# Attention and token-shift FFN on eight cores: half-tile LayerNorm statistics, 128-row bias matmuls, and groups moved to other steps

## The edit

The statistics of a LayerNorm tile become two list items, one for each half of 512 columns, and the aggregate a third. For the second LayerNorm each half stands two steps behind the O group that it reads, the aggregate two steps behind the first half, and it is put between VectorE's two row copies of a step. The first LayerNorm of the second sequence is split in the same way in window 0. The reciprocal and the product for the softmax's sum, `alpha`, are split too. The bias matmul that starts each V and O group reads 128 rows instead of 3: `ones3` whole, and `bias3` with zeros in the other rows. R, F and G groups and `mixr` move by two steps in most windows (by four in window 4, by one in window 7), the Q groups by two, and in window 4 four of block five's eight Q groups go from steps 56 to 59 to steps 32 to 35. A transposed load of `hT` in window 4 goes from step 8 to 12.

```diff
@@ window_groups
+    between = {i: [] for i in range(64)}
+    def mid(i, *item):
+        between[i].append(item)
         for t in range(16):
-            put(3 * t + 2, "ln1", 16 + t)
-            put(3 * t + 4, "norm", "ln1", 16 + t)
+            put(3 * t + 4, "stat", "ln1", 16 + t, 0)
+            put(3 * t + 5, "stat", "ln1", 16 + t, 1)
+            mid(3 * t + 6, "ln1", 16 + t)
+            put(3 * t + 6, "norm", "ln1", 16 + t)
             if t + 6 < 16:
-                put(3 * t + 4, "xl", 22 + t)
+                put(3 * t + 6, "xl", 22 + t)
     if w > 0:
-        post_groups(put, w - 1, 2 if w == 4 else 0)
+        post_groups(put, mid, w - 1, {4: 6, 7: 0}.get(w, 2))
         if w < 7 and w != 4:
             for d in range(8):
-                put(54 + d, "grp", "Q", w + 1, d, 0)
+                put(56 + d, "grp", "Q", w + 1, d, 0)
...
-            put(8, "hT", 1, 1, 1, w)
+            put(12, "hT", 1, 1, 1, w)
...
             for d in range(8):
-                put(56 + d, "grp", "Q", 5, d, 0)
+                put(32 + d if d < 4 else 56 + d, "grp", "Q", 5, d, 0)
...
         for lt in range(4):
-            put(56 + lt, "xload", w, lt)
+            put((60 if w == 4 else 58) + lt, "xload", w, lt)
@@ post_groups
-    put(1, "alpha", w)
+    put(1, "recip", w)
+    mid(2, "alpha", w)
...
             put(10 + 2 * lt + half, "grp", "O", w, half, lt)
-        put(12 + 2 * lt, "ln2", w, lt)
-        put(14 + 2 * lt, "norm", "ln2", w, lt)
+            put(12 + 2 * lt + half, "stat", "ln2", w, lt, half)
+        mid(14 + 2 * lt, "ln2", w, lt)
+        put(15 + 2 * lt, "norm", "ln2", w, lt)
     turn = {0: 20, 1: 20, 3: 24}.get(w, 18)
     for lt in range(4):
-        put(max(turn, 15 + 2 * lt), "mixk", w, lt)
-    if w == 6:
-        late = -1
+        put(max(turn, (18, 20, 20, 21)[lt]), "mixk", w, lt)
@@ build_order
             while pend:
                 order.append(("ev",) + pend.pop(0))
+            for item in between[i]:
+                order.append(item)
             order.append(("rowb", p, mh))
@@ tensor
-                    e.matmul(po, ones3[0:3, :], bias3[0:3, bc:bc + 512], start=True, stop=False)
+                    e.matmul(po, ones3[:, :], bias3[:, bc:bc + 512], start=True, stop=False)
@@ vector
+            elif kind == "stat":
+                tile, half = item[1:-1], item[-1]
...
+                    if w < 7 or lt < 3:
+                        e.wait_ge(s_oa, 8 * w + 2 * lt + half + 1)
+                    else:
+                        e.wait_ge(*ev(gno[("O", w, half, lt)]))
+                    src = xr_[lt]
+                if n >= 4 and half == 0:
+                    e.wait_ge(s_norm, n - 3)
+                e.bn_stats(st[:, j * 12 + 6 * half:j * 12 + 6 * half + 6],
+                           src[:, half * 512:(half + 1) * 512]).then_inc(s_bn, 1)
             elif kind in ("ln1", "ln2"):
...
-                    if w < 7 or lt < 3:
-                        e.wait_ge(s_oa, 8 * w + 2 * lt + 2)
...
-                e.bn_stats(st[:, j * 12:j * 12 + 6], src[:, 0:512]).then_inc(s_bn, 1)
-                e.bn_stats(st[:, j * 12 + 6:j * 12 + 12], src[:, 512:1024]).then_inc(s_bn, 1)
                 e.wait_ge(s_bn, 2 * n + 2)
                 e.bn_aggr(mv[:, 2 * j:2 * j + 2], st[:, j * 12:(j + 1) * 12]).then_inc(s_mv, 1)
@@ gpsimd
                 e.memset(ones3[:, :], 1.0).then_inc(s_ini, 1)
+                e.memset(bias3[:, :], 0.0).then_inc(s_ini, 1)
```

More of the change, by code:

```diff
@@ L101, in window_groups @@
         for lt in range(4):
-            put(56 + lt, "xload", w, lt)
+            put((60 if w == 4 else 58) + lt, "xload", w, lt)
     else:
         last_block(put)
-    return at
+    return at, between
 def last_block(put):
@@ L120, in last_block @@
             put(54 + 2 * lt + half, "grp", "O", 7, half, lt)
+        for half in range(2):
+            put(57 + 2 * lt, "stat", "ln2", 7, lt, half)
         put(57 + 2 * lt, "ln2", 7, lt)
@@ L137, in last_stages @@
     add(("grp", "R", 7, 0, 0))
+    for half in range(2):
+        add(("stat", "ln2", 7, 3, half))
     add(("ln2", 7, 3))
@@ L153, in last_stages, with post_groups @@
             add(("grp", "G", 7, half, lt))
-def post_groups(put, w, late):
-    put(1, "alpha", w)
+def post_groups(put, mid, w, late):
+    put(1, "recip", w)
+    mid(2, "alpha", w)
     for half in range(2):
@@ L200, in build_order @@
         if n < 16:
+            for half in range(2):
+                order.append(("stat", "ln1", n, half))
             order.append(("ln1", n))
@@ L212, in build_order @@
     for w in range(NWIN):
-        at = window_groups(w)
+        at, between = window_groups(w)
         for i in range(64):
@@ L659, in _ @@
                         e.wait_ge(s_bias, 16)
-                        e.wait_ge(s_ini, 3)
+                        e.wait_ge(s_ini, 4)
                     bc = (0 if what == "V" else 1024) + b * 512
-                    e.matmul(po, ones3[0:3, :], bias3[0:3, bc:bc + 512], start=True, stop=False)
+                    e.matmul(po, ones3[:, :], bias3[:, bc:bc + 512], start=True, stop=False)
                 for m in range(8):
@@ L696, in _ @@
                                         op0=OP.mult, op1=OP.min, accum_out=col).then_inc(s_row, 1)
+            elif kind == "stat":
+                tile, half = item[1:-1], item[-1]
+                n = norm_no[tile]
+                j = n % 4
+                if tile[0] == "ln1":
+                    src, sem_x, cnt = ln1_x(tile[1])
+                    if half == 0:
+                        e.wait_ge(sem_x, cnt)
+                else:
+                    _, w, lt = tile
+                    if w < 7 or lt < 3:
+                        e.wait_ge(s_oa, 8 * w + 2 * lt + half + 1)
+                    else:
+                        e.wait_ge(*ev(gno[("O", w, half, lt)]))
[4 more added lines that the diff above has]
+                           src[:, half * 512:(half + 1) * 512]).then_inc(s_bn, 1)
             elif kind in ("ln1", "ln2"):
@@ L770, in _ @@
                                 op=OP.mult).then_inc(s_al, 1)
+            elif kind == "recip":
+                w = item[1]
+                e.wait_ge(s_exp, 64 * (w + 1))
+                e.reciprocal(rz[:, :], zb[:, (w % 2) * 64:(w % 2) * 64 + 64]).then_inc(s_al, 1)
             elif kind == "alpha":
                 w = item[1]
-                e.wait_ge(s_exp, 64 * (w + 1))
                 if w >= 2:
@@ L776, in _ @@
                 z = zb[:, (w % 2) * 64:(w % 2) * 64 + 64]
-                e.reciprocal(rz[:, :], z).then_inc(s_al, 1)
                 e.wait_ge(s_al, 2 * w + 1)
```

## The computation

```python
# x: (16, 2048, 1024) float32; 16 heads of 64 columns
h = _layernorm(x)
q, k, v = split((h @ w_in.T + b_in).reshape(b, l, 16, -1), 3)
att = softmax(einsum('blhd,bmhd->blmh', q, k) / 8, axis=2)
opt = einsum('blmh,blhd->blhd', att, v).reshape(b, l, d)   # v is that of the query row: sum(att) * v
x = x + opt @ w_out.T + b_out
h = _layernorm(x); hp = h shifted by one token
xr, xk = mu_r * h + (1 - mu_r) * hp, mu_k * h + (1 - mu_k) * hp
out = x + sigmoid(xr @ W_r.T) * (square(relu(xk @ W_k.T)) @ W_v.T)
```

## Where the time went without the edit

| what | before |
|---|---|
| time, median of 3 runs | 1526.33 us (1521.41 to 1527.71) |
| the profiled execution's own time | 1525.4 us |
| span of its slowest core | 1523.8 us (all cores 1516.7 to 1523.8) |
| busy: TensorE, VectorE, ScalarE, GpSimd | 1314.4, 1370.6, 1338.9, 821.3 us |
| row copies on VectorE (lines 691 and 695), four groups | 483.6, 506.5, 132.1, 138.6 us |
| granted TensorE clock, slowest core | 0.959 |

### Its profile

How to read it: one execution, slowest core, us unless ns; L and a number is a source line. 1 busy time by engine, 2 the same in 40 slices (tenths; PEclk the granted TensorE clock), 3 DMA queues, 4 the chain that set the end, 5 groups by cost and what they waited for, 6 DMA issues and landing times.

```text
span 1523.8 us, 26104 instructions; the slowest of 8 cores (1516.7 to 1523.8 us)
## 1 busy us (share of the span) xinstructions
PE 1314.4 (86%) x6396; PEld 449.4 (29%) x6396; DVE 1370.6 (90%) x2310; ACT 1338.9 (88%) x1543; POOL 821.3 (54%) x896
## 2 busy tenths in 40 slices
PE   3666769889997999799998899889998999889858
PEld 2221213223332333233332233223332333223224
DVE  5699999899999999999989899899999999989874
ACT  4789899899999999899989899889988999889832
POOL 3211101497437872497335963497437772497672
PEclk9878789999999999999999999999999999999989
DMA  8996565578855345513863237413542246323641
GB/s 243 196 171 160 97 145 142 109 158 188 230 131 130 105 155 163 134 35 112 229 131 84 70 128 208 117 35 129 201 111 83 84 150 159 101 91 118 187 133 61
DMA packets 156117, 206.24 MB, mean 135 GB/s; under 512 B 123139, under 2 KB 123139, under 8 KB 143110
## 3 DMA queue, kind: packets, MB, share of 16 engines
q1 hardware_dynamic: 154438, 185.71, 42.0%
q0 software_dynamic: 1536, 18.88, 9.0%
HBM read 170.99 MB, written 37.76 MB: 137 GB/s over the span
## 4 chain that ended last, share of the span: by engine, by line
PE 34%; issue 29%; POOL 14%; DVE 11%; ACT 9%; DMA 2%; DVEq 1%; POOLq 0%; SPq 0%; ACTq 0%
PE pacc L671 25%; PE sg L602 7%; ACT srow L812 6%; DVE srow L695 4%; POOL x_r L1056 3%; DVE srow L691 2%; DVE st L713 2%; POOL xrT L994 2%; POOL xkT L1009 2%; DVE st L714 2%; PE pacc L662 1%; POOL optT L1063 1%; DMA wbuf<-wscr 1%; POOL opb L1020 1%; ACT tmp L878 1%
## 5 line engine op out<-in xcount | busy, mean ns | idle before, releaser
L812 ACT ACTIVATE srow<-srow,nm 128x2048 f32<-128x2048 f32 x404 | 813.3, 2016 | 52.1 <-DVE srow L695 51.3
L695 DVE TENSOR_SCALAR_CACHE_REDUCE srow<-sg,nm 128x1024 f32<-128x1024 f32 x404 | 506.5, 1281 | 25.7 <-PE sg L602 22.0
L691 DVE TENSOR_SCALAR_CACHE_REDUCE srow<-sg 128x1024 f32<-128x1024 f32 x404 | 483.6, 1221 | 19.5 <-PE sg L602 14.3
L602 PE MATMUL sg<-kb,qb 64*128 64x512 bf16 x2048 | 321.1, 392 | 120.7 <-DVE srow L695 68.1
L812 ACT ACTIVATE x_ln<-x_ln,nm 128x2048 f32<-128x2048 f32 x108 | 218.7, 2025 | 32.6 <-DVE x_ln L695 32.4
L671 PE MATMUL pacc<-wbuf,optT 128*128 128x512 bf16 x928 | 222.9, 384 | 2.2
L671 PE MATMUL pacc<-hT,wbuf 128*128 128x512 bf16 x768 | 195.3, 400 | 11.1 <-ACT kb L848 4.4
L1049 POOL TENSOR_TENSOR opb<-tmp,alpha 128x512 bf16<-128x512 f32 x56 | 58.1, 1042 | 250.1 <-DVE alpha L779 182.9
L602 PEld LDWEIGHTS sg<-kb,qb 64*128 64x128 bf16 x2048 | 62.7, 94 | 352.4 <-issue 352.4
L695 DVE TENSOR_SCALAR_CACHE_REDUCE x_ln<-sg,nm 128x1024 f32<-128x1024 f32 x108 | 138.6, 1283 | 18.0 <-PE sg L602 15.2
L671 PE MATMUL pacc<-xkT,wbuf 128*128 128x512 bf16 x544 | 132.5, 387 | 12.0 <-POOL xkT L1009 8.0
(11 more groups left out here) (97 smaller groups left out, 1534.9 us busy)
## 6 DMA issues: line engine op xcount, KB each, us to landing
wbuf<-wscr SPq DMA_DIRECT2D x91, 1024.0 KB, 5.9
x_r<-x_in SPq DMA_DIRECT2D x50, 512.0 KB, 9.2
out_tm<-x_r SPq DMA_DIRECT2D x64, 256.0 KB, 2.6
wscr<-wpk POOLq DMA_DIRECT2D x14, 1024.0 KB, 12.0
hscr<-kb SPq DMA_DIRECT2D x24, 256.0 KB, 7.4
x_ln<-x_in SPq DMA_DIRECT2D x8, 512.0 KB, 11.5
srow<-x_in SPq DMA_DIRECT2D x6, 512.0 KB, 18.4
srow<-wscr SPq DMA_DIRECT2D x3, 1024.0 KB, 5.0
```

The source lines that it names most:

```text
L602: mm = e.matmul(sg[(2 * n + ab) % 3][:, h * 512:(h + 1) * 512], qb[r0:r0 + 64, qo:qo + 128], kb[r0:r0 + 64, ko + h * 512:ko + (h + 1) * 51 ...
L691: e.tensor_scalar(s_rows(r, 0), src, 1.0, BIG, op0=OP.mult, op1=OP.min, accum_out=col).then_inc(s_row, 1)
L695: e.tensor_scalar(s_rows(r, 1), src, 1.0, nm[:, (r % 4) * 2:(r % 4) * 2 + 1], op0=OP.mult, op1=OP.min, accum_out=col).then_inc(s_row, 1)
L812: e.activation(s_full(r), s_full(r), AF.Exp, bias=nm[:, (r % 4) * 2 + 1:(r % 4) * 2 + 2], scale=-1.0, accum_out=zb[:, zc:zc + 1]).then_inc ...
```

## Expected

VectorE's row copies were taken to set the pace in the windows. 18 us off its waits, perhaps 8 from shift and clock, less some 4 coming back, left about 22 us: 1504 us, range 1488 to 1522 us.

## Timing with the edit

The edit saved 1.7% of the run time.

The changed kernel takes 1500.11 us (median of 4 runs, 1494.62 to 1501.67), the kernel before 1525.3 us beside it: a ratio of 0.9829, 95% interval 0.9807 to 0.9851. The profiled execution took 1499.7 us, its slowest core 1498.2 us (all cores 1485.3 to 1498.2). Four of the experiments ran on a chip whose cores 0 to 3 had a lower clock in every run, the kernel before too, so their times are given for cores 4 to 7 alone (the median of these cores, then the median of the runs in which they had no lower clock). By this measure the kernel before took 1519.2 us there, and the changed kernel, on its own chip, 1490.3 us.

The account below looks back on a forecast made before the run.

Parts of the forecast that it names:

- the O stage on VectorE: O stage: VectorE's waits for GpSimd's sum before tile statistics, 18.7 us, should all but vanish, for 18 us.
- The FFN and the clock: TensorE's 8.0 us wait for shifted tiles mostly goes and a smoother O stage may lift the clock: perhaps 8 us together.
- The 128-row bias matmul: Bias matmul starting V and O groups: streams the same 512 columns with 128 rows, so no gain was given.
- What was to come back: VectorE in the windows: some 4 us of the gain return as waits for score matmuls.
- The way to the other side: Each window's start: late weights or tiles cost 3 to 4 us in seven windows, ending near 1530 us; slower given 0.10.

## Review

### Why the prediction was right, with a gain and a loss both put too low

The forecast was 1504 us; the changed kernel takes 1500.1 us, 25.2 us less than the kernel before, a ratio of 0.983.

**The main cause is the O stage on VectorE, as said.** VectorE's row copies set the pace of a window, and before the statistics of nearly each LayerNorm tile it stopped 0.76 us for GpSimd's sum. With the change that wait, 18.7 us in all, is gone, and a tile's share of the stage fell from 7.13 to 5.96 us. Putting only the statistics back, in one piece at their old step, brought the time back to that of the kernel before (1518.6 against 1519.2 us on the same cores). The statistics alone, put into the kernel before, shortened the O stages as much (33.7 us in windows 3, 5 and 6), but there less than half of the gain reached the end (ratio 0.993). The rest needs the moved groups beside it, above all those of window 4, which took 175.3 us there and 166.8 us in a run that kept the change's window 4.

**The size of that term was the mis-sized one: 18 us were forecast, and the O stages of windows 1 to 7 won 28.8 us.** I had counted the wait alone. In windows 5 and 6 the stage took 39.1 us before, 38.6 to 38.7 with the change and only the statistics in one piece at their old step, 35.1 with them in one piece a step later, so that the wait is gone, and 33.5 with the change. So 3.5 to 3.6 us come from the later step: the waits for GpSimd's sum (2.4 us in a window with the old statistics put back, 2.8 us in the kernel before), and some 1 us for which the next copies then waited for scores behind the stage. Another 1.56 us come from the pieces: the aggregate between two copies no longer waits for its statistics and no longer stops the copies.

**The FFN and the clock: 8 us were forecast, and steps 32 to 47 of windows 1 to 7 won 9.8 us.** The 8.0 us for which TensorE had waited for the mixed tiles (the first token-shift result, which F reads) did go, as said. Half of the 9.8 us is in window 4, where the longest of these waits stood: TensorE waited 4.4 to 4.7 us at F's first step, VectorE then 5.8 to 6.7 us for scores, and with F four steps later both are gone and the stretch takes 4.9 us less. With the statistics alone on the kernel before, F and the Q groups of window 4 at their old steps, TensorE waited 20.9 us for the mixed tiles, 4.5 us of it there, and the stretch was as long as before (45.5 against 45.0 us). The clock is not shown to have given anything. It rose from 0.92 and 0.87 to 0.98 and 1.00 between the slowest cores of the two traces, but five of the eight cores had 1.00 there before, and over the O stage of window 4 three cores were below 1.00 before (0.88 to 0.92) and six after (0.91 to 0.96).

Outside window 4 the moves of F, R, G and Q bring little: with them undone, and the mixed tiles left at their new steps, the ratio was 0.986 (0.9831 to 0.9889). What they save where F waits for the mixed tiles (16.7 us in that run) they lose at the weight loads.

**The 128-row bias matmul was given nothing, and it does a little.** With 3 rows again, windows 3, 5 and 6 took 1.0 us more each. It streams the same 512 columns, as I argued, but behind the 3-row matmul the next weight load starts only 0.32 us after it, behind the 128-row one it is hidden: 0.10 us for each V group. Steps 0 to 9 of windows 1 to 7, the V groups, won 4.2 us in all. In the whole time (0.984 against 0.983) it can't be told from the scatter.

**What was to come back.** I had taken off 4 us for new waits for score matmuls. VectorE's waits for scores went from 68.5 to 70.7 us on the slowest core, so the size was near. The way to the other side, weights or tiles that arrive late at each window's start, 3 to 4 us in seven windows, stood in no term of the sum, and it came true in part. Weights came late in steps 48 to 55 of two windows: 7.7 us in window 1 and 5.2 us in window 7. On the slowest core TensorE waited 6.89 us in window 1 for the second half of the G weights: its load was issued behind two casts of other weights that GpSimd now sends 2.6 us apart (360.2 and 362.8 us), 17.1 us apart before (357.9 and 375.0 us). In window 7 the load of the O weights stands in SyncE's queue among loads and stores of residual tiles, and TensorE waited 4.89 us. With the moves undone both stretches were back near their old length (19.74 and 22.31 us). The O weights of windows 1, 2 and 4 were late too, 3.2, 2.8 and 3.8 us on the slowest core. That is why the O stage of window 4 won nothing in this execution (39.2 us, 39.0 before): it took 36.1 us on the core that waited 1.9 us for them, and 39.6 to 40.0 us on the three that waited 3.8 us. It took 34.9 us with the moves undone outside window 4, but also 35.7 us with the moves in place and only the bias matmul at 3 rows, so this loss changes from run to run. Window 0 lost 4.4 us, and it is 189.3 us again where its first LayerNorm has the old places, against 193.1; which of its moves does that was not tried.

So the number held by errors that nearly cancel, and that is partly luck: the forecast was 18 + 8 - 4 = 22 us, the windows show 28.8 + 9.8 + 4.2 - 17.3 = 25.5 us. The O stage was put 11 us too low, the losses in windows 0, 1 and 7 some 13 us too low, the V groups were left out, and the FFN was near.

Left open: what the four moved Q groups of window 4 do by themselves, since no run moved them and F apart; where the 4.9 us that steps 32 to 47 won in the other windows come from; and the total of the bias matmul.

### What to carry to other kernels

Where an engine paces the kernel and runs one list in order, a short item that waits for another engine's result costs its wait and its pipeline gaps at each occurrence: give the producer one more step, and put an item that needs the one just made (an aggregate behind its statistics) behind other work. A consumer that moves later pulls a chain with it; look on every engine for what now stands ahead of it: here three mixed tiles in front of one scale turned the gain into a loss of 12.6 us. And when groups move, follow the weight loads: two late loads took back 12.9 us of the gain, and a third the gain of one O stage.

### What the hardware showed that I had not expected

A matmul of 3 rows does not take longer than one of 128 (0.38 and 0.39 us), but it delays what follows: the next full load of weights starts 0.32 us after it instead of 0.02 us. The Trainium skill, on the page "TensorE: Matmul & The Clock Gate", section "Step-by-step: what each phase is for", says that a weight load's timing follows the columns and that the row count does not matter there. The load itself agrees (0.09 us with 3 rows, 0.10 us with 128). That sentence does not tell when the next load may start, and there the 3 rows cost.

The statistics of two halves back to back take 1.28 us and the aggregate starts 0.11 us behind them; between two row copies it starts at once, and the pair of copies with the aggregate inside (1122.31 to 1124.66) takes 2.35 us, against 2.29 us for a pair without it (1144.94 to 1147.23 in the same trace). An aggregate of 0.20 us costs 0.06 us there.
